# A two-layer gated cross-attention kernel: TensorE's pieces cut into half steps, gate and up signalled apart, and a new order for head and loop body

## The chip, the cores and the metric

One core of one Trainium2 chip. The metric is the device time of one execution of the kernel in microseconds (us). The kernel before was run three times and then once more under the profiler; both are in the table further down. Matrix multiplies run on TensorE (PE), its weight loads are listed as PEld, and the other engines are VectorE (DVE), ScalarE (ACT), GpSimd (POOL) and SyncE (SP), which here only issues DMAs.

## What is computed

The input is x (16 samples, 256 rows, 256 features), a context of 77 rows per sample and the weights of two layers. Each layer adds a cross-attention and a feed-forward, both gated:

```
x = x + tanh(g_xattn[0]) * attn0(layernorm(x), ctx)      # 16 heads of 16, mask, W_q W_k W_v W_o
x = x + tanh(g_ffn[0])   * ffn0(layernorm(x))            # 256 -> 704 (gate, up) -> 256
x = x + tanh(g_xattn[1]) * attn1(layernorm(x), ctx)      # 16 heads of 64, own layernorm, rope, biases
x = x + tanh(g_ffn[1])   * ffn1(layernorm(x))            # 256 -> 1024 -> 256
```

In `ffn0` every linear first quantizes its input and its weight to a 4-bit grid in blocks of 16 (maximum of a block / 6 as scale) and `h = silu(gate) * up`, quantized again before the down projection. In `ffn1` the hidden vector passes ten butterfly stages, an exact gelu, and ten more; the kernel multiplies these butterflies into the weights once, at its start, so that for each sample only two dense products and the gelu are left. All of it is float32.

## The kernel before

**Stages of a sample.** A sample of 256 rows is two tiles of 128 rows (t = 0, 1). The work of one sample is cut into named pieces. Those of the first layer begin with `a_`, those of the second with `b_`, and each engine has a function for its own part of a piece (nested functions in the blocks of `flamingo_kernel`):

- `a_T` transposes the normalised x, `a_q` projects it, `a_s0`, `a_s1` are the scores of a tile (TensorE), their maximum and subtraction (VectorE, `top`, lines 1503 and 1505), the exponential (ScalarE, line 774), sum and reciprocal (`a_m0`, `a_m1`, lines 1514, 1516) and the product with the reciprocal (GpSimd, `a_n0`, `a_n1`, line 614). `a_pt0`, `a_pt1` transpose the probabilities of a tile in three groups of 4, 4 and 2 chunks (`GROUPS`) into the banks A0 and A1 in turn, and ScalarE copies each group out. `a_o` multiplies with the values, `a_y0`, `a_y1` project and are added to x.
- `a_fT` transposes the quantized input of the feed-forward (quantized on VectorE by `a_fnm`, `a_fe`, `a_fr`). `a_gu0` to `a_gu3` compute gate (bank A0) and up (bank A1) for a quarter of the hidden values; ScalarE takes the tanh of A0 (line 808), VectorE combines it with both banks (lines 1585, 1588). `a_hq`, `a_he`, `a_hr` quantize h on VectorE, `a_hT` transposes it, `a_d` is the down projection.
- `b_T`, `b_q0` to `b_q3`, `b_s0`, `b_s1`, `b_pt0` to `b_pt7`, `b_o0` to `b_o3`, `b_y0`, `b_y1` are the same steps of the second attention; `b_q` goes through VectorE (line 1643) and GpSimd (lines 620, 621) for the rope. `b_fT`, `b_e0` to `b_e3` (expansion, then Gelu on ScalarE, line 842), `b_c0`, `b_c1` (contraction) are the second feed-forward.

**Order of the work.** The order on each engine is written out by hand in ten strings at the end of the file. `ORDER_PE`, `ORDER_DVE`, `ORDER_ACT`, `ORDER_POOL` and `ORDER_SP` give one body of the loop; a name such as `b_e0:2` means piece `b_e0` of the sample two behind. So a body works on three samples at once: it is the first part of sample i, the middle of i - 1 and the end of i - 2. `BEGIN_...` gives the head: everything that prepares weights, keys and values (`k1_0` to `k1_15`, `v1_0` to `v1_9`, `uA`, `dC` and so on), mixed with the pieces of samples 0 and 1 (`@1`). `schedule` writes out the head, then the bodies 0 to 2, runs a loop over the bodies 3 to 15, and writes out two more in which only the later samples are left. Bodies 2 to 15, fourteen of them, hold a full set of pieces.

**What ties the engines.** Each piece waits on semaphores that count finished pieces of other engines (`pe.wait_ge(a.pt, ...)`), and raises one of its own at its end. PSUM has two tiles of four banks: `psA` (called Sc[0] to Sc[3], for scores, `b_q` and `b_o`) and `psB` (A0, A1, B0, B1). SP issues, in the order of `ORDER_SP`, the loads of keys and values of a sample, the load of x of the next sample (`a_x`, line 509, possible once `x1` of the sample is there) and the store of a finished sample (`b_y`, line 561, which waits for `b_c1` on VectorE). ScalarE holds one table of functions at a time; an ACT_TABLE_LOAD stands in its order wherever the function asked for isn't in the table. Tanh never has one ahead of it, Exp after Gelu and Gelu after Exp do.

The waits of the gate and up step and of the transposes of the probabilities on TensorE, before:

```
pe.wait_ge(a.pn, T * i + t + 1)
for g, (m0, m1) in enumerate(GROUPS):
    n = len(GROUPS) * t + g
    if n >= 2:
        pe.wait_ge(a.pt, 2 * len(GROUPS) * i + n - 1)
```

Of the kernel before, what the change touches and what calls it, by code (L numbers as in the profile page):

```python
# [156 lines left out]
def flamingo_kernel(nc, x, ctxt, lens, mask, g_xattn, g_ffn, w_q0, w_k0, w_v0, w_o0, w_gate, w_up, w_down,  # L157
# [4 lines left out]
    with es:  # L162
# [698 lines left out]
        def _(pe):  # L861
# [330 lines left out]
            def b_q(g):  # L1192
                def piece(j):
                    if g == 0:
# [3 lines left out]
                    for e in range(2):  # L1198
                        for c in range(C):
                            last = mm(Sc[g][:, e * S:(e + 1) * S], wq1[:, c, g * 256 + e:(g + 1) * 256:2], xT_b[:, c, :],  # L1200
                                      c == 0, c == C - 1)
                    last.then_inc(b.q_ps, 1)
                return piece

            def b_s(t):
                def piece(j):
                    if t == 0:
                        pe.wait_ge(b.k_in, 32 * j + 32)
                        pe.wait_ge(b.q, G * j + G)
                    else:  # L1210
                        pe.wait_ge(b.sub, T * j + 1)
                    for r in range(4):
                        mm(Sc[r][:, 0:QH * K], onesb[32 * r:32 * r + 1, :], bc(lrow[32 * r:32 * r + 1, :], 1, QH), True, False)
                    for g in range(G):
# [42 lines left out]
            def b_e(n):  # L1257
                def piece(j):
                    if n == 0:
# [5 lines left out]
                    for m in (2 * n, 2 * n + 1):
                        for c in range(C):
                            last = mm((B1, B0)[n % 2][:, (m % 2) * S:(m % 2) * S + S], wexp[:, c, m * P:(m + 1) * P], xT_g[:, c, :],
                                      c == 0, c == C - 1)
                    last.then_inc(b.e_ps, 1)
                return piece  # L1270

            def b_c(t):
                def piece(j):
                    pe.wait_ge(b.g, 4 * j + 4)
                    for m in range(MF):
                        last = mm((B0, B1)[t][:, 0:D], gT[:, m, t * P:(t + 1) * P], wcon[:, m, :], m == 0, m == MF - 1)
                    last.then_inc(b.c2_ps, 1)
# [4 lines left out]
                          **{f"a_s{t}": a_s(t) for t in both}, **{f"a_pt{t}": a_pt(t) for t in both},  # L1282
                          **{f"a_y{t}": a_y(t) for t in both}, **{f"a_gu{n}": a_gu(n) for n in range(4)},
                          **{f"a_hT{t}": a_hT(t) for t in both}, **{f"a_d{t}": a_d(t) for t in both},
                          **{f"b_q{g}": b_q(g) for g in range(G)}, **{f"b_s{t}": b_s(t) for t in both},
# [492 lines left out]
```

## Time and profile before

| | us |
|---|---|
| three runs | 1380.14, 1385.72, 1388.91 (median 1385.72) |
| profiled execution, its own time | 1379.8 |
| its span, first to last instruction | 1377.7 |
| PE busy | 1290.1 |
| DVE busy | 1048.0 |
| ACT busy | 495.2 |
| POOL busy | 325.7 |

The profile is of one execution. Its time is 0.4% below the median of the three runs, so sums are made against 1379.8 us and carried over to the median. Busy time of PE counts an instruction to its modelled end, which lies after the next one's start. The distance of two starts is therefore the better measure of what a group of matmuls costs, and an idle time in square brackets understates a stall by the tail of the group before. A float32 matmul is two records in the trace; a transpose is one.

### The profile page before, as it was taken

The numbers are of one execution on the slowest core, as the hardware profiler recorded it, in microseconds if no ns is written. First come the engines' busy times: TensorE is split into PE (matmuls) and PEld (weight loads), VectorE is DVE, ScalarE is ACT, GpSimd is POOL, SyncE is SP. The second block draws the span as 40 slices with busy tenths as digits, with TensorE's granted clock in tenths as the row PEclk, the third lists the DMA queues.
The fourth block names the chain that finished last, engine by engine and source line by source line (L and its number), as shares of the span: only waits on it lengthen the run. The fifth ranks groups of instructions, "written<-read, shape, count | busy, mean of one in ns | idle before, by whom it ended". The sixth has DMA issues, their size and how long they took to land.

```text
span 1377.7 us, 24032 instructions
## 1 busy us (share of the span) xinstructions
PE 1290.1 (94%) x8852; PEld 977.3 (71%) x8852; DVE 1048.0 (76%) x2022; ACT 495.2 (36%) x900; POOL 325.7 (24%) x297
## 2 busy tenths in 40 slices
PE   6988997999999999999999999999999999999887
PEld 5564675677777777777768687777777777777665
DVE  5687887879787878787887878797878787878531
ACT  3441331333343434334343434333434343343231
POOL 0010013131413132232222221314141322322120
PEclk9899998999999999999999999999999999999989
DMA  8828340001010101010000101010101010100000
GB/s 210 210 61 188 119 133 22 13 1 43 1 41 0 40 1 30 11 30 11 22 19 0 41 0 41 0 41 0 41 0 40 1 30 11 30 11 17 10 9 8
DMA packets 95571, 52.92 MB, mean 38 GB/s; under 512 B 66321, under 2 KB 90177, under 8 KB 95282
## 3 DMA queue, kind: packets, MB, share of 16 engines
q1 hardware_dynamic: 91442, 49.26, 14.4%
q10 hardware_dynamic: 4096, 3.22, 0.8%
q8 instruction: 21, 0.34, 0.1%
q14 instruction: 12, 0.10, 0.0%
HBM read 32.28 MB, written 20.18 MB: 38 GB/s over the span
## 4 chain that ended last, share of the span: by engine, by line
PE 76%; DVE 6%; DMA 5%; ACT 5%; issue 4%; SPq 2%; POOL 1%; DVEq 0%; ACTq 0%; POOLq 0%
PE psB L863 45%; PE psA L863 23%; PE psB L866 7%; ACT AR L649 3%; DMA xa<-in_x 2%; DVE sm L1514 1%; ACT AR L774 1%; DMA scr_v<-v 1%; PE psA L866 1%; DMA xb<-in_L_xattn_W_v 1%; DMA kp<-scr_k 1%; DMA scr_v<-xb 1%; DVE xb L1520 1%; DVE nm L1503 0%; POOL AR L614 0%
## 5 line engine op out<-in xcount | busy, mean ns | idle before, releaser
L614 POOL TENSOR_TENSOR AR<-AR,rl 128x1232 f32<-128x1232 f32 x64 | 143.3, 2248 | 611.1 <-DVE rl L1516 611.1
L649 ACT ACTIVATE AR<-psB 77x512 f32<-77x512 f32 (+2 forms) x256 | 134.9, 565 | 174.6 <-PE psB L866 137.9
L866 PE MATMUL psB<-ident,AR 128*77 128x128 f32 (+2 forms) x1024 | 149.6, 285 | 29.2 <-ACT AR L649 11.6
L866 PEld LDWEIGHTS psB<-ident,AR 128*77 128x77 f32 (+2 forms) x1024 | 112.5, 145 | 77.8 <-ACT AR L649 35.6
L863 PE MATMUL psB<-wo,AR 128*128 128x256 f32 x640 | 149.0, 384 | 1.8
L863 PEld LDWEIGHTS psB<-wo,AR 128*128 128x128 f32 x640 | 117.9, 190 | 22.7 <-ACT AR L649 5.1
L863 PE MATMUL psB<-AR,wexp 128*128 128x256 f32 x512 | 120.9, 386 | 0.7 <-ACT AR L649 0.7
L808 ACT ACTIVATE AR<-psB 128x352 f32<-128x352 f32 x64 | 29.6, 463 | 255.0 <-PE psB L863 255.0
L774 ACT ACTIVATE AR<-AR 128x1232 f32<-128x1232 f32 x64 | 78.8, 1230 | 115.2 <-DVE AR L1505 114.9
L863 PE MATMUL psB<-wcon,AR 128*128 128x256 f32 x512 | 117.3, 382 | 1.3 <-ACT AR L842 0.9
L863 PE MATMUL psA<-xT_b,wq 128*128 128x256 f32 x512 | 113.2, 379 | 0.0
L1503 DVE TENSOR_REDUCE nm<-psA 128x16 f32<-128x1232 f32 x64 | 91.1, 1423 | 24.7 <-PE psA L863 24.7
L1643 DVE SCALAR_TENSOR_TENSOR AR<-psA,bq,rope 128x256 f32<-128x256 f32 x256 | 104.7, 475 | 6.4 <-PE psA L863 5.6
L863 PEld LDWEIGHTS psB<-wcon,AR 128*128 128x128 f32 x512 | 95.9, 190 | 18.5 <-ACT AR L842 3.7
L863 PEld LDWEIGHTS psB<-AR,wexp 128*128 128x128 f32 x512 | 97.1, 194 | 15.8 <-ACT AR L649 1.1
L863 PEld LDWEIGHTS psA<-xT_b,wq 128*128 128x128 f32 x512 | 100.3, 196 | 10.3 <-issue 0.2
L1514 DVE TENSOR_REDUCE sm<-AR 128x16 f32<-128x1232 f32 x64 | 91.5, 1430 | 4.1 <-ACT AR L774 4.0
L863 PE MATMUL psB<-wd_T,AR 128*128 128x256 f32 (+1 forms) x384 | 94.3, 387 | 0.0
L1505 DVE TENSOR_TENSOR AR<-psA,nm 128x1232 f32<-128x1232 f32 x64 | 92.2, 1441 | 2.2
L863 PE MATMUL psB<-wg_T,xT_a 128*128 128x352 f32 x256 | 89.3, 472 | 1.4 <-DVE AR L1588 0.7
L863 PE MATMUL psB<-wu_T,xT_a 128*128 128x352 f32 x256 | 87.4, 464 | 0.0
L863 PEld LDWEIGHTS psB<-wd_T,AR 128*128 128x128 f32 (+1 forms) x384 | 70.2, 189 | 19.0 <-issue 10.6
(163 smaller groups left out, 1986.3 us busy)
## 6 DMA issues: line engine op xcount, KB each, us to landing
scr_k<-AR SPq DMA_DIRECT2D x24, 308.0 KB, 2.8
v<-scr_v SPq DMA_DIRECT2D x16, 308.0 KB
kr<-scr_k SPq DMA_DIRECT2D x16, 308.0 KB, 3.6
xa<-in_x SPq DMA_DIRECT2D x16, 256.0 KB, 3.0
out<-XB SPq DMA_DIRECT2D x16, 256.0 KB, 2.2
scr_v<-v SPq DMA_DIRECT2D x12, 256.0 KB, 3.4
kp<-scr_k SPq DMA_DIRECT2D x16, 154.0 KB, 2.9
scr_v<-xb SPq DMA_DIRECT2D x6, 256.0 KB, 2.9
```

Of the source, the lines that this page charges most:

```text
L614: nc.gpsimd.tensor_tensor(p_[t], p_[t], bc(rl[:, t, :].rearrange("p (r h) -> p r h", r=4), 3, K), ALU.mult).then_inc(s.pn, 1)
L649: nc.scalar.activation(dst, src, ACT.Copy).then_inc(s, 1)
L774: nc.scalar.activation(p_(t), p_(t), ACT.Exp).then_inc(s.p, 1)
L808: nc.scalar.activation(th[:, n % 2, :], A0[:, 0:HB], ACT.Tanh, scale=0.5).then_inc(a.th, 1)
L863: return nc.tensor.matmul(out_, lhsT, rhs, start=start, stop=stop, skip_group_check=True)
L866: return nc.tensor.transpose(out_, in_, ident[0:rows, 0:rows])
L1503: st.did(V.tensor_reduce(out=m4, axis=AX_X, op=ALU.max, negate=True, in_=scores4))
L1505: V.tensor_tensor(p_[t], scores4, bc(m4, 3, K), ALU.add).then_inc(s.sub, 1)
L1514: st.did(V.tensor_reduce(out=sm[:, t, :].rearrange("p (r h) -> p r h", r=4), in_=p_[t], axis=AX_X, op=ALU.add))
L1520: V.scalar_tensor_tensor(out=dst, in0=bank[:, 0:D], scalar=tg[:, gate:gate + 1], in1=src, op0=ALU.mult, op1=ALU.add).then_inc(done, 1)
L1643: last = V.scalar_tensor_tensor(out=rt[:, g % 2, f], in0=Sc[g][:, e * S:(e + 1) * S], scalar=bq1[:, g, e:e + 1], in1=rope[:, r, :], op0=AL ...
```

## The change

1. TensorE's longer pieces are cut in two, so that the order can place the halves apart: `b_q` by its half, `b_s`, `b_y`, `b_c`, `a_d` by half of their sum, `b_e` into eight. The semaphore is raised after the second half alone, so the other engines see no difference. ScalarE and VectorE keep their whole pieces.
2. `a_gu` on TensorE becomes `a_g` and `a_u`. Gate raises a new semaphore `g_ps`, on which ScalarE's tanh waits, and up raises `gu_ps`, on which VectorE waits too.
3. `a_pt0` and `a_pt1` become six pieces `a_pt0` to `a_pt5`, a group each, on TensorE and on ScalarE. The wait for bank A0 (n = 0) is now on `hqT`, that for A1 (n = 1) on `x2`.
4. The ten strings of the order are new.

Core of the diff, without the strings:

```diff
+        self.g_ps = sem("a_g_ps")
...
-            def a_pt(t):
+            def a_pt(n):
+                t, (m0, m1) = n // len(GROUPS), GROUPS[n % len(GROUPS)]
...
-                    for g, (m0, m1) in enumerate(GROUPS):
...
+                    act.wait_ge(a.pt_ps, 2 * len(GROUPS) * i + n + 1)
...
-                    act.wait_ge(a.gu_ps, 4 * i + n + 1)
+                    act.wait_ge(a.g_ps, 4 * i + n + 1)
...
-                    if t == 0 and not (isinstance(i, int) and i == 0):
-                        pe.wait_ge(a.x2, T * i)
+                    if n < 2 and not (isinstance(i, int) and i == 0):
+                        pe.wait_ge((a.hqT, a.x2)[n], T * i)
...
-                    for w, bank in ((wg_T, A0), (wu_T, A1)):
-                        for c in range(C):
-                            last = mm(bank[:, 0:HB], xT_a[:, c, t * P:(t + 1) * P], w[:, c, hh * HB:(hh + 1) * HB],
-                                      c == 0, c == C - 1)
+                    for c in range(C):
+                        last = mm(A0[:, 0:HB], xT_a[:, c, t * P:(t + 1) * P], wg_T[:, c, hh * HB:(hh + 1) * HB], c == 0, c == C - 1)
+                    last.then_inc(a.g_ps, 1)
+                return piece
+
+            def a_u(n):
+                def piece(i):
+                    t, hh = n // 2, n % 2
+                    for c in range(C):
+                        last = mm(A1[:, 0:HB], xT_a[:, c, t * P:(t + 1) * P], wu_T[:, c, hh * HB:(hh + 1) * HB], c == 0, c == C - 1)
                     last.then_inc(a.gu_ps, 1)
...
-            def b_c(t):
+            def b_c(t, half):
                 def piece(j):
-                    pe.wait_ge(b.g, 4 * j + 4)
-                    for m in range(MF):
+                    if half == 0:
+                        pe.wait_ge(b.g, 4 * j + 4)
+                    for m in range(4 * half, 4 * half + 4):
...
+                    dve.wait_ge(a.gu_ps, 4 * i + n + 1)
```

`b_y`, `a_d`, `b_q`, `b_s` and `b_e` are cut in the manner of `b_c`. One line of the strings, of ScalarE's body:

```diff
-    "a_oT:0 b_fT:2 b_T:1 b_e0:2 a_fT:0 a_gu0:0 b_e1:2 a_gu1:0 b_e2:2 b_e3:2 b_s0:1 a_gu2:0 b_s1:1 a_gu3:0 b_pt0:1 "
+    "a_gu3:1 b_pt6:2 b_pt7:2 b_oT0:2 b_oT1:2 a_T:0 b_oT2:2 b_oT3:2 a_q:0 a_hT0:1 a_s0:0 a_hT1:1 b_fT:2 b_e0:2 "
```

The order on TensorE in the middle of a body, before, from the last group of the probabilities' transposes (`ident,AR`) over `a_o` (`AR,v`), `b_fT` (`ident,XB` into psB), `a_y` (`wo,AR`), `b_T` (`ident,XB` into psA) and `b_e0` (`AR,wexp`) to `b_q`:

```order
L866 MATMUL psB<-ident,AR 128x128 x2
L1118 REGISTER_ALU
L1119 ISA
L863 MATMUL psB<-AR,v 32x256 x16
L866 MATMUL psB<-ident,XB 128x128 x4
L863 MATMUL psB<-wo,AR 128x256 x4
L1184 REGISTER_ALU
L866 MATMUL psA<-ident,XB 128x128 x4
L863 MATMUL psB<-AR,wexp 128x256 x4
L863 MATMUL psA<-xT_b,wq 128x256 x16
```

The same place now, from `b_fT` to the first two of the four parts of `b_q`:

```order
L1268 ISA
L867 MATMUL psB<-ident,XB 128x128 x4
L864 MATMUL psB<-AR,wexp 128x256 x4
L867 MATMUL psB<-ident,AR 128x128 x8
L864 MATMUL psB<-AR,wexp 128x256 x2
L1195 REGISTER_ALU
L867 MATMUL psA<-ident,XB 128x128 x4
L864 MATMUL psB<-AR,wexp 128x256 x2
L1111 ISA
L867 MATMUL psB<-ident,AR 128x128 x2
L864 MATMUL psA<-xT_b,wq 128x256 x8
```

`b_e0` stands right behind `b_fT`, and the probabilities' transposes are spread between parts of `b_e` and `b_q`.

ScalarE in the loop body, before, from the last two copies of the probabilities over the copies `a_oT`, `b_fT`, `b_T` to the Gelu of `b_e0` (line 842), `a_fT`, a tanh and the Gelu of `b_e1`:

```order
L649 ACTIVATE AR<-psB 128x512 x2
L824 ACTIVATE xT_b<-psA,lnb,lng 128x256 x2
L842 ACT_TABLE_LOAD
L842 ACTIVATE AR<-psB,bexp 128x256 x2
L649 ACTIVATE xT_a<-psB 128x512
L805 ISA
L808 ACTIVATE AR<-psB 128x352
L842 ACTIVATE AR<-psB,bexp 128x256 x2
```

ScalarE now, from the copy `b_fT` over the Gelu of `b_e0`, the copy `a_pt0`, the Exp of `a_s1` (line 775) and the copy `b_T` to `a_pt1`:

```order
L650 ACTIVATE AR<-psB 128x512
L843 ACT_TABLE_LOAD
L843 ACTIVATE AR<-psB,bexp 128x256 x2
L791 ISA
L650 ACTIVATE AR<-psB 128x4x128
L774 REGISTER_ALU
L775 ACT_TABLE_LOAD
L775 ACTIVATE AR<-AR 128x4x308
L825 ACTIVATE xT_b<-psA,lnb,lng 128x256 x2
L791 REGISTER_ALU
L650 ACTIVATE AR<-psB 128x4x128
```

An Exp stands now between the first Gelu and the other three, and a body has four table loads, two to Gelu and two to Exp, where it had two.

SP at the start of a body, before (kp are the keys of the first layer, kr and lrow those of the second):

```order
L517 DMA kp<-scr_k 128x4x77
L509 ISA
L509 DMA xa<-in_x 128x2x256
L547 ISA
L548 ISA
L548 DMA kr<-scr_k 128x8x77
L549 REGISTER_ALU
L549 DMA lrow<-scr_l 128x77
```

and now:

```order
L549 ISA
L549 DMA kr<-scr_k 128x8x77
L550 REGISTER_ALU
L550 DMA lrow<-scr_l 128x77
L517 REGISTER_ALU
L518 ISA
L518 DMA kp<-scr_k 128x4x77
L510 ISA
L510 DMA xa<-in_x 128x2x256
```

The load of x, which came second behind the store of the finished sample, is now fourth.

## Rows read from the trace of the kernel before

**Rows 1.** The page: busy time by engine, share of the span and instructions.

```profile
PE 1290.1 (94%) x8852; PEld 977.3 (71%) x8852; DVE 1048.0 (76%) x2022; ACT 495.2 (36%) x900; POOL 325.7 (24%) x297
```

**Rows 2.** Windows: stretch, busy us (count) PE PEld DVE ACT POOL, PEclk, DMA, GB/s.

```profile
0.00:47.00 47.00, 33.94 (x121) 23.88 (x122) 23.28 (x61) 19.11 (x37) 2.96 (x7) 0.93 0.83 220
...
209.50:253.30 43.80, 35.33 (x264) 26.02 (x265) 34.30 (x72) 9.60 (x17) 11.69 (x12) 0.84 0.06 15
...
545.80:618.90 73.10, 70.79 (x520) 54.50 (x520) 58.78 (x112) 27.48 (x51) 19.99 (x18) 1.00 0.08 19
1278.80:1327.40 48.60, 42.41 (x310) 35.73 (x308) 25.49 (x50) 11.87 (x23) 11.88 (x13) 0.93 0.02 7
```

**Rows 3.** Timeline of PE in one body: start, length, operation [idle before <-releaser].

```profile
545.79 0.65 PE L866 MATMUL psB<-ident,xn_a 128*128 128x128 f32 x4
...
564.46 2.95 PE L863 MATMUL psB<-wd_T,AR 128*128 128x256 f32 x12
568.08 1.09 PE L866 MATMUL psB<-ident,AR 128*128 128x128 f32 x8 [0.68 <-DVE xb L1520]
...
572.25 1.93 PE L863 MATMUL psB<-AR,v 128*32 128x256 f32 x32 [0.55 <-ACT AR L649]
...
574.89 1.99 PE L863 MATMUL psB<-wo,AR 128*128 128x256 f32 x8
...
578.89 7.07 PE L863 MATMUL psA<-xT_b,wq 128*128 128x256 f32 x32
...
596.39 1.91 PE L863 MATMUL psA<-kr,AR 32*128 32x77 f32 x64
...
613.53 1.15 PE L866 MATMUL psB<-ident,AR 128*77 128x128 f32 x8 [0.25 <-ACT AR L649]
...
616.65 1.08 PE L863 MATMUL psA<-AR,v 77*64 77x256 f32 x8
...
618.92 0.65 PE L866 MATMUL psB<-ident,xn_a 128*128 128x128 f32 x4 [0.16 <-DVE xn_a L1493]
```

**Rows 4.** Timeline of ACT in the same body.

```profile
546.48 0.60 ACT L649 ACTIVATE xT_a<-psB 128x512 f32<-128x512 f32 x1
...
555.55 1.23 ACT L774 ACTIVATE AR<-AR 128x1232 f32<-128x1232 f32 x1 [3.40 <-DVE AR L1505]
...
577.36 1.02 ACT L824 ACTIVATE xT_b<-psA,lnb,lng 128x256 f32<-128x256 f32 x2 [1.96 <-PE psA L866]
578.40 1.28 ACT L842 ACT_TABLE_LOAD   x1
579.69 0.84 ACT L842 ACTIVATE AR<-psB,bexp 128x256 f32<-128x256 f32 x2
```

**Rows 5.** Timeline of DVE in the same body.

```profile
554.08 1.44 DVE L1505 TENSOR_TENSOR AR<-psA,nm 128x1232 f32<-128x1232 f32 x1
...
577.45 0.75 DVE L1484 BATCH_NORM_STATS2 st_f<-x 128x6 f32<-128x256 f32 x2
...
579.51 0.73 DVE L1564 TENSOR_SCALAR xn_a<-x,mv_f,rs_f 128x256 f32<-128x256 f32 x2 [0.82 <-POOL rs_f L580]
...
583.47 0.69 DVE L1324 TENSOR_TENSOR AR<-AR 128x512 f32<-128x512 f32 x1
...
585.53 4.91 DVE L1643 SCALAR_TENSOR_TENSOR AR<-psA,bq,rope 128x256 f32<-128x256 f32 x12
```

**Rows 6.** Timeline of SP and DVE at the seam to the next body.

```profile
610.85 0.43 SPq L561 DMA_DIRECT2D out<-XB  x1
...
612.69 0.47 SPq L509 DMA_DIRECT2D xa<-in_x  x1
613.45 0.55 SPq L548 DMA_DIRECT2D kr<-scr_k  x1
...
615.68 0.75 DVE L1484 BATCH_NORM_STATS2 st_a<-xa 128x6 f32<-128x256 f32 x2 [0.48 <-DMA xa<-in_x]
```

**Rows 7.** Timeline of PE in the tail.

```profile
1298.34 1.11 PE L866 MATMUL psB<-ident,XB 128*128 128x128 f32 x4 [4.50 <-DVE XB L1493]
```

More of the change, by code:

```diff
@@ L849, in _ @@
                            **{f"b_s{t}": scores(b, lambda t: pbf[:, t, :], t) for t in range(T)},
-                           **{f"a_pt{t}": a_pt(t) for t in range(T)},
+                           **{f"a_pt{n}": a_pt(n) for n in range(2 * len(GROUPS))},
                            **{f"b_pt{n}": pt(b, ptB, B0, B1, n, n % T, n // T) for n in range(8)},
@@ L1190, in b_T, with b_q @@
                 x_T(xn_b, Sc[0]).then_inc(b.T_ps, 1)
-            def b_q(g):
+            def b_q(g, e):
                 def piece(j):
-                    if g == 0:
+                    if g == 0 and e == 0:
                         if isinstance(j, int) and j == 0:
@@ L1197, in piece, with b_s @@
                         pe.wait_ge(b.xT, j + 1)
[L1198 to L1202, printed above, removed]
+                    for c in range(C):
+                        last = mm(Sc[g][:, e * S:(e + 1) * S], wq1[:, c, g * 256 + e:(g + 1) * 256:2], xT_b[:, c, :], c == 0, c == C - 1)
+                    if e:
+                        last.then_inc(b.q_ps, 1)
                 return piece
-            def b_s(t):
+            def b_s(t, half):
                 def piece(j):
[L1207 to L1214, printed above, removed]
+                    if half == 0:
+                        if t == 0:
+                            pe.wait_ge(b.k_in, 32 * j + 32)
+                            pe.wait_ge(b.q, G * j + G)
+                        else:
+                            pe.wait_ge(b.sub, T * j + 1)
+                        for r in range(4):
+                            mm(Sc[r][:, 0:QH * K], onesb[32 * r:32 * r + 1, :], bc(lrow[32 * r:32 * r + 1, :], 1, QH), True, False)
+                    for g in (2 * half, 2 * half + 1):
                         for e in range(2):
@@ L1218, in piece @@
                                           kr[32 * r:32 * r + 32, g, e, :], False, e == 1)
-                    last.then_inc(b.s_ps, 1)
+                    if half:
+                        last.then_inc(b.s_ps, 1)
                 return piece
@@ L1240, in b_o, with b_y @@
                 return piece
-            def b_y(t):
+            def b_y(t, half):
                 def piece(j):
-                    pe.wait_ge(b.pt, 8 * j + 8)
-                    for m in range(M1):
+                    if half == 0:
+                        pe.wait_ge(b.pt, 8 * j + 8)
+                    for m in range(4 * half, 4 * half + 4):
                         if m % 2 == 0:
@@ L1248, in piece @@
                         last = mm((B0, B1)[t][:, 0:D], oT1[:, m, t * P:(t + 1) * P], wo1[:, m, :], m == 0, m == M1 - 1)
-                    last.then_inc(b.y_ps, 1)
+                    if half:
+                        last.then_inc(b.y_ps, 1)
                 return piece
@@ L1262, in piece @@
                             pe.wait_ge(pre_ev, E["end"])
-                    if n >= 2:
+                    if n >= 2 and m % 2 == 0:
                         pe.wait_ge(b.g, 4 * j + n - 1)
[L1265 to L1269, printed above, removed]
+                    for c in range(C):
+                        last = mm((B1, B0)[n % 2][:, (m % 2) * S:(m % 2) * S + S], wexp[:, c, m * P:(m + 1) * P], xT_g[:, c, :],
+                                  c == 0, c == C - 1)
+                    if m % 2:
+                        last.then_inc(b.e_ps, 1)
                 return piece
-            def b_c(t):
+            def b_c(t, half):
                 def piece(j):
-                    pe.wait_ge(b.g, 4 * j + 4)
-                    for m in range(MF):
+                    if half == 0:
+                        pe.wait_ge(b.g, 4 * j + 4)
+                    for m in range(4 * half, 4 * half + 4):
                         last = mm((B0, B1)[t][:, 0:D], gT[:, m, t * P:(t + 1) * P], wcon[:, m, :], m == 0, m == MF - 1)
-                    last.then_inc(b.c2_ps, 1)
+                    if half:
+                        last.then_inc(b.c2_ps, 1)
                 return piece
@@ L1281, in _ @@
             schedule(pe, BEGIN_PE, ORDER_PE, {"a_T": a_T, "a_q": a_q, "a_fT": a_fT, "b_T": b_T, "b_fT": b_fT, "a_o": a_o,
[L1282 to L1285, printed above, removed]
+                          **{f"a_s{t}": a_s(t) for t in both}, **{f"a_pt{n}": a_pt(n) for n in range(2 * len(GROUPS))},
+                          **{f"a_y{t}": a_y(t) for t in both}, **{f"a_g{n}": a_g(n) for n in range(4)}, **{f"a_u{n}": a_u(n) for n in range(4)},
+                          **{f"a_hT{t}": a_hT(t) for t in both}, **{f"a_d{t}{h}": a_d(t, h) for t in both for h in range(2)},
+                          **{f"b_q{g}{e}": b_q(g, e) for g in range(G) for e in range(2)}, **{f"b_s{t}{h}": b_s(t, h) for t in both for h in range(2)},
                           **{f"b_pt{n}": b_pt(n) for n in range(8)}, **{f"b_o{g}": b_o(g) for g in range(G)},
-                          **{f"b_y{t}": b_y(t) for t in both},
-                          **{f"b_e{n}": b_e(n) for n in range(4)}, **{f"b_c{t}": b_c(t) for t in both}},
+                          **{f"b_y{t}{h}": b_y(t, h) for t in both for h in range(2)},
+                          **{f"b_e{m}": b_e(m) for m in range(MF)}, **{f"b_c{t}{h}": b_c(t, h) for t in both for h in range(2)}},
                      {"kT": kT, "k0": k0, "v0": v0p, "kN": kN, "bc": bf_bc, "uT": up_T, "g": fp4_T(0, raw_g, "g"), "u": fp4_T(1, raw_u, "u"),
```

59 lines of the change are left out of this document (29 added, 30 removed), and 46 rows, old and new, of tables (BEGIN_ACT, BEGIN_DVE, BEGIN_PE, ORDER_ACT).

## The prediction

> **What bounds the kernel now.** I read the page first, then windows, then the timelines of one body engine by engine. The page shows TensorE busy 94% of the span and the next engine, VectorE, 76% [rows 1]. The window on one body, 73.1 us from one `a_T` to the next, shows PE at 70.8 us with the clock at full speed (1.00, 2.4 GHz), VectorE at 58.8, ScalarE at 27.5 and DMA at 0.08 [rows 2]. So TensorE sets the pace. A new order can't shorten its matmuls; it can only fill or open the holes between them. Fourteen full bodies are 1024 us of the 1378, hence 0.1 us in a body is 1.4 us.
>
> **Holes of a body now.** A float32 matmul of 256 columns costs 0.43 us (`b_q`: 16 matmuls, 32 records, 7.07 us less a tail of 0.16), a transpose 0.11 (8 of them take 0.44 more than 4) [rows 3]. By starts: `a_d1` has issued its last record at 567.25 (564.46 + 2.95 - 0.16) and the transposes of the probabilities start at 568.08: 0.83. Those 20 transposes cost 2.2 but `a_o` starts only 4.17 later: 1.97 lost, since banks A0 and A1 are copied out by ScalarE before they are reused. `a_o` and `b_fT` (1.86 + 0.44) end at 574.55, `a_y0` starts at 574.89: 0.34. In `b_pt` 0.25, before `a_T` about 0.2. Together **3.6 us a body** [rows 3].
>
> **The change, part by part.** No arithmetic is added. Halves cost nothing in themselves (same matmuls, a semaphore at the end of the second); if each of the some ten new seams cost PE a register wait it would be bounded by 0 and by the 0.16 of a record's tail, and I take 0, since consecutive pieces follow one another without idle in the rows. The gate signal lets tanh start one `a_u` (1.2 us) earlier; it was not what PE waited for, and it now covers a placement where `b_c` or `b_pt` stands between. The value of the change is thus in the order. I walk the new body with the old durations.
>
> (a) The holes around `a_pt`, 0.83 + 1.97 + 0.34 = 3.1 us, go: every group now has a part of `b_e` or `b_q` (0.43 to 3.5 us) behind it, more than a copy of 0.6 [rows 3, 4].
>
> (b) `b_e0` now stands right behind `b_fT`. A copy starts 0.69 after its transposes start (545.79 to 546.48), takes 0.60, and the hand-over 0.05: 1.34, of which 0.44 are the transposes. **+0.9**, with nothing to cover it [rows 3, 4].
>
> (c) `b_q` waits for the copy `b_T`. In ScalarE's order this stands behind Gelu of `b_e0`, copy `a_pt0`, a table load to Exp and the Exp of `a_s1`. From the end of `b_e1`: 0.84 + 0.5 (a copy behind another instruction) + 1.28 + 1.23 + 1.02 + 0.2 for hand-overs = 5.1 us [rows 4]. PE has `a_pt0`, `a_pt1`, `b_e2`, `b_T`, `b_e3`, `a_pt2` meanwhile: 10 transposes in groups and 4 more, 1.5, and four matmuls, 1.7: 3.3. **+1.8.** VectorE's side of this is shorter: from `a_d1` the residual 0.4, statistics 1.2, `a_s1` 2.9, normalising 0.7, 5.3 with hand-overs, so `b_T` is about 0.85 late and lies inside the 1.8. Without the table load the hole would be 0.85.
>
> (d) The second half of the scores, `b_s1`, waits for VectorE's subtraction of `b_s0`, which is queued behind `b_q3`, `a_y`, the statistics and the quantizing. From the end of `b_q`: 4.91/3 = 1.64, two residuals of 0.41, 2.06 (577.45 to 579.51, with the wait for POOL), 3.96 (579.51 to 583.47), 2 x 1.44 = 2.9, hand-overs 0.2: 11.6 [rows 5]. PE has four matmuls of `a_y`, eight of `b_e`, eight of `b_c`: 8.6, and `b_s0` 2.05, with 0.2 where scores and matmuls change over: 10.9 [rows 3]. **+0.7.**
>
> (e) `a_g0` right behind `a_fT`: as (b), **+0.9**. `a_fT` itself waits for quantizing's last part, 2.06 (583.47 to 585.53), while PE runs `b_s1`, 2.05: nothing [rows 3, 5].
>
> (f) At the seam the load of x is issued behind two more DMAs. Now: store issued 610.85, x issued 612.69, landed and used 615.68, `a_T` 618.92, in all 8.07. To it come two DMAs at 0.76 each and `a_hr0` between the statistics and `a_T`, three instructions of 704 columns, 2.7 by 0.69 for 512 columns: 12.3 us [rows 5, 6]. PE's own stretch was 7.9 and gains `b_pt6`, `b_pt7` and three `b_o` at 1.0 each: 11.9 to 12.0 [rows 3]. **+0.3.** What is queued behind a late x: on VectorE `a_hr0`, `a_gu3`, `a_nm`, and on those `a_T`.
>
> Sum 0.9 + 1.8 + 0.7 + 0.9 + 0.3 = 4.6 against 3.6: **+1.0 us a body, +14 us for fourteen**. Bounds: if (d) and (f) vanish and (c) falls to 0.85, 2.65, which is -13 us; if each of the six is 0.2 longer, +31 us.
>
> **Table loads.** ScalarE has four in a body instead of two, 2.6 us more on an engine with 45 us to spare; only the one in (c) lies on the path. The row shows 1.28 us, with the Gelu 0.01 behind it [rows 4]. The Trainium skill (ScalarE: Activation LUTs, What ACT_TABLE_LOAD costs) adds to a load of 1283 ns a drain of 1380 ns for each switch of set; by it (c) would be 1.38 longer and the loop 19 us. The row disagrees, and the sum goes without it.
>
> **Head.** Order matters there too, and holes are large: in 209.5 to 253.3 PE is busy 35.3 of 43.8 us at a clock of 0.84, in the first 47 us 33.9 at 0.93 [rows 2]. The new head puts the transposes of the normalised context ahead of the broadcast products that wait for DMAs, and `b_q` of sample 0 among the transposes of sample 1. Walking it, the same holes of VectorE (scores back to back without filler) come back near the end; I get 7 us less, between 16 less and 5 more, half of the 13 + 8.5 us that stand open in these two windows being the nearest measure of what can be won.
>
> **Tail.** `b_fT` waited 4.50 us because VectorE did both residuals first [rows 7]; the new order puts `b_fst` and `b_fnm` ahead of `a_d1`, so about 4 go, 0.9 of (b) come back, and the clock, 0.93 in this window after the wait [rows 2], gives 1 to 2: -5.5, between -8 and -2.
>
> **Sum:** +14 - 7 - 5.5 = +1.5 us on 1379.8, 1381.3 for the profiled execution. That one lay 5.9 us under the median of the runs, so 1387 us for the median.
>
> **Rivals.**
> 1. *The filler works better than the walk* (faster). VectorE catches up at (d) and (f), which have a margin of only 0.3 to 0.7, and the Exp slips forward: 2.65 us a body, -13, with head and tail -12.5: -26, 1360 us. For it: DMA and VectorE have 14 us of slack in a body [rows 2]. Against: (b) and (e) depend on no slack.
> 2. *The load of x takes over the seam* (slower). It is queued behind the second layer's keys, which were behind it. PE gets there some 0.3 us before the path of (f), so it decides from the first further delay on, and all of it counts fourteen times: at 1.5 us later (two more issue distances), +21: 1408 us. Against: x takes 3.0 us from issue to use now, and the DMA share is low.
> 3. *A switch of table costs its drain on this path*: 1.38 us more in (c), +19: 1406 us. Only if the Exp behind a load behaves otherwise than the Gelu of rows 4.
> 4. *The change doesn't do what it says*: the six groups still wait one for another, because ScalarE's copies `a_pt1` to `a_pt5` stand behind that Exp. `a_pt3` and `a_pt4` then lose up to 1 us a body, inside the slower half of the range: +14, 1401 us.
>
> **Chances.** Forecast 0.47, rival 1 0.25, rival 2 0.13, rival 3 0.05, rival 4 0.10. A measurement of this kernel tells about 1% (14 us). The forecast's own range is 1372 to 1400; to the sides go rival 1 and the worse head, hence 1362 to 1408. Faster by over 1%: rival 1 and a little of the forecast's edge, 0.28. Slower by over 1%: rivals 2 and 3 and most of rival 4, 0.26. Within: 0.46.
>
> **What would show it.** In the new profile a body from `a_T` to `a_T` of 74.1 us. PE idle of about 0.7 (brackets) before the first `AR,wexp` group and before the first `wg_T` group of a body, released by ScalarE copies; 1.5 before the first `xT_b,wq`, released by line 825; 0.5 before `b_s1`, released by VectorE's subtraction; four loads of 1.28 in a body. None before the probabilities' transposes. First full body starting about 7 us earlier, `b_fT` in the tail with under 1 us of wait. A body under 73.1 us makes the loop part wrong; one over 75 would point to rival 2 if `a_T` waits over 1 us, or to 3 if the hole at `xT_b,wq` exceeds 2.5.

## The result, and where the loss came from

The changed kernel runs in 1402.45 us (median of four runs, 1399.45 to 1403.51) against 1385.07 before in the same session: ratio 1.0112 [1.0078, 1.0146], slower by 1.1%. The forecast was 1387 (1362 to 1408), with a change too small to measure as the likeliest case (0.46); slower by over 1% had 0.26. So 1402.45 lies inside the range, but outside the forecast's own part of it (1372 to 1400), in the room left for the slower rivals. The profiled execution took 1399.45 us (span 1397.6), where the sum of the prediction gave 1381.3.

The page after: busy time, and the chain that ended last by engine, and then the chain of the kernel before.

```profile
PE 1281.4 (92%) x8852; PEld 981.3 (70%) x8852; DVE 1030.8 (74%) x2022; ACT 529.5 (38%) x928; POOL 332.8 (24%) x297
...
PE 61%; DVE 15%; issue 8%; ACT 5%; DMA 4%; SPq 4%; POOL 2%; DVEq 0%; POOLq 0%; ACTq 0%
```

```profile
PE 76%; DVE 6%; DMA 5%; ACT 5%; issue 4%; SPq 2%; POOL 1%; DVEq 0%; ACTq 0%; POOLq 0%
```

TensorE has as many instructions as before and is busy 9 us less, in a span 20 us longer [rows 1]: no work was added, so the time is idle time of TensorE, and in four bodies a lower clock, as shown further down. The chain says what stands in it: its part on TensorE is 61% where it was 76%, and VectorE, the DMAs and SP hold 23% where they held 13%.

Windows after: the head's first 47 us, its end, one body from `a_T` to `a_T`, the tail (columns as in [rows 2]).

```profile
0.00:47.00 47.00, 34.86 (x128) 24.36 (x129) 23.51 (x62) 21.64 (x43) 2.97 (x7) 0.92 0.81 213
209.50:253.30 43.80, 35.12 (x295) 25.77 (x295) 34.49 (x70) 11.26 (x20) 12.13 (x12) 0.83 0.08 19
555.79:630.43 74.64, 69.80 (x520) 54.48 (x521) 57.58 (x112) 29.88 (x51) 20.58 (x18) 1.00 0.08 19
1300.00:1349.00 49.00, 45.49 (x342) 36.76 (x340) 29.31 (x56) 14.98 (x27) 11.81 (x13) 1.00 0.03 7
```

The body shown takes 74.64 us against 73.13 [rows 2, 3]. Over 13 bodies the mean is 75.06 ((1231.03 - 255.32) / 13) against 73.13 ((1204.07 - 253.33) / 13). The balance of the 20 us between the two spans: the first full body starts 2.0 later (255.32 for 253.33), 13 bodies give +25, and from the last `a_T` to the end it is 166.6 instead of 173.6, so -7.

One body after on PE, rows with a hole and their neighbours.

```profile
555.79 0.65 PE L867 MATMUL psB<-ident,xn_a 128*128 128x128 f32 x4 [1.40 <-DVE xn_a L1511]
...
574.99 0.66 PE L867 MATMUL psB<-ident,XB 128*128 128x128 f32 x4
576.34 1.99 PE L864 MATMUL psB<-AR,wexp 128*128 128x256 f32 x8 [0.69 <-ACT AR L650]
578.16 1.04 PE L867 MATMUL psB<-ident,AR 128*128 128x128 f32 x8
579.04 1.03 PE L864 MATMUL psB<-AR,wexp 128*128 128x256 f32 x4
580.58 0.65 PE L867 MATMUL psA<-ident,XB 128*128 128x128 f32 x4 [0.52 <-DVE XB L1511]
...
581.94 0.38 PE L867 MATMUL psB<-ident,AR 128*128 128x128 f32 x2
583.20 3.73 PE L864 MATMUL psA<-xT_b,wq 128*128 128x256 f32 x16 [0.88 <-ACT xT_b L825]
...
600.66 3.72 PE L864 MATMUL psB<-wcon,AR 128*128 128x256 f32 x16
604.94 0.31 PE L864 MATMUL psA<-lrow,onesb 1*128 1x308 bf16 x4 [0.56 <-DVE AR L1523]
...
606.99 0.66 PE L867 MATMUL psB<-ident,xn_a 128*128 128x128 f32 x4
608.33 1.45 PE L864 MATMUL psB<-wg_T,xT_a 128*128 128x352 f32 x4 [0.69 <-ACT xT_a L650]
...
626.12 2.81 PE L864 MATMUL psA<-AR,v 77*64 77x256 f32 x24
630.43 1.11 PE L867 MATMUL psB<-ident,xn_a 128*128 128x128 f32 x4 [1.50 <-DVE xn_a L1511]
631.33 3.02 PE L864 MATMUL psB<-wo,AR 128*128 128x256 f32 x8
```

What to see: no hole is left at the probabilities' transposes (`ident,AR`, six groups), where 3.1 us stood [rows 3]. By starts, the new holes are 0.91 before `b_e0` (576.34 - 574.99 - 0.44), 0.67 before `b_T`, 1.04 before `b_q`, 0.84 before `b_s1` and 0.90 before `a_g0`. One at `a_T` is added. The last row is slower than the same work elsewhere: its four matmuls (eight records) take 2.86 us to the next start instead of 1.73, and the granted clock is 0.62 between 631.33 and 634.30.

The seam on SP and on VectorE after, for [rows 6].

```profile
617.59 0.42 SPq L562 DMA_DIRECT2D out<-XB  x1
...
620.94 0.47 SPq L510 DMA_DIRECT2D xa<-in_x  x1
```

```profile
624.52 0.75 DVE L1502 BATCH_NORM_STATS2 st_a<-xa 128x6 f32<-128x256 f32 x2 [2.37 <-DMA xa<-in_x]
...
629.56 0.73 DVE L1511 TENSOR_SCALAR xn_a<-xa,mv_a,ra_a 128x256 f32<-128x256 f32 x2
```

From the store's issue (617.59) x is issued after 3.35, as worked out. It is used 3.58 later (before: 2.99), VectorE needs 5.04 to `xn_a`, and `a_T` starts at 630.43: 12.84 us. VectorE idles 2.37 of them ahead of `st_a`, with `a_hr0`, which needs nothing of x, queued behind it. The other bodies say the same: where x is used 3.14 us after its issue, the idle before `a_T` is 1.05 (brackets), at 3.68 it is 1.59, and at 4.58 it is 2.56. The mean over 13 bodies is 1.43.

### The profile page after: what moved, and what is told of

It reads as the page before. It is cut to its first block, busy times and chain, and to the rows that moved or that the text cites. A ratio compares the mean times of both kernels' runs of the same rounds, so it can differ in the third digit from the quotient of the medians.

```text
span 1397.6 us, 24122 instructions
## 1 busy us (share of the span) xinstructions
PE 1281.4 (92%) x8852; PEld 981.3 (70%) x8852; DVE 1030.8 (74%) x2022; ACT 529.5 (38%) x928; POOL 332.8 (24%) x297
## 4 chain that ended last, share of the span: by engine, by line
PE 61%; DVE 15%; issue 8%; ACT 5%; DMA 4%; SPq 4%; POOL 2%; DVEq 0%; POOLq 0%; ACTq 0%
PE psB L864 35%; PE psA L864 19%; PE psB L867 6%; DMA xa<-in_x 3%; DVE AR L1523 2%; DVE nm L1521 2%; DVE AR L1662 2%; ACT L775 1%; ACT AR L650 1%; ACT xT_b L825 1%; DVE AR L1342 1%; DVE AR L1344 1%; POOL rs_f L581 1%; DVE am L1323 1%; DVE AR L1333 1%
## 5 line engine op out<-in xcount | busy, mean ns | idle before, releaser
L864 PE MATMUL psB<-wo,AR 128*128 128x256 f32 x640 | 157.2, 391 | 0.0
L867 PE MATMUL psB<-ident,AR 128*77 128x128 f32 (+2 forms) x1024 | 143.9, 279 | 6.3 <-DVE XB L1538 3.3
L867 PEld LDWEIGHTS psB<-ident,AR 128*77 128x77 f32 (+2 forms) x1024 | 121.4, 146 | 37.8 <-issue 7.3
L864 PE MATMUL psA<-xT_b,wq 128*128 128x256 f32 x512 | 126.5, 391 | 14.0 <-ACT xT_b L825 14.0
L864 PEld LDWEIGHTS psB<-wo,AR 128*128 128x128 f32 x640 | 121.6, 196 | 21.7 <-issue 6.2
L864 PE MATMUL psB<-AR,wexp 128*128 128x256 f32 x512 | 124.0, 387 | 11.0 <-ACT AR L650 11.0
L864 PEld LDWEIGHTS psA<-xT_b,wq 128*128 128x128 f32 x512 | 96.9, 199 | 32.6 <-ACT xT_b L825 16.4
L843 ACT ACTIVATE AR<-psB,bexp 128x256 f32<-128x256 f32 x128 | 53.8, 472 | 93.4 <-PE psB L864 93.2
```

The lines of the kernel that those rows point to most:

```text
L843: last = nc.scalar.activation(gT[:, m, :], (B1, B0)[n % 2][:, (m % 2) * S:(m % 2) * S + S], ACT.Gelu, bias=bexp[:, m:m + 1])
L864: return nc.tensor.matmul(out_, lhsT, rhs, start=start, stop=stop, skip_group_check=True)
L867: return nc.tensor.transpose(out_, in_, ident[0:rows, 0:rows])
```

## Experiments

The kernel before, measured again beside these kernels, has medians of 1384.4 to 1385.7 us. All ratios are against it. Bodies are means over 13. All kernels but one (named there) have the new code, and only strings are edited.

**Does the seam hold the loss?** The changed kernel with the keys `kp` and x first again, as in the kernel before:

```diff
 ORDER_SP = (
-    "b_k:1 a_k:0 a_x:0 b_v:1 a_v:0 b_y:2 ")
+    "a_k:0 a_x:0 b_k:1 b_v:1 a_v:0 b_y:2 ")
```

> The changed kernel with SP's loads back in the old order (keys of layer one and x ahead of the keys of layer two). Theory: the late x is the seam's hole; x then is used 1.5 to 2.1 us earlier, the 1.4 us idle before a_T falls under 0.3, and the drops of the clock behind that hole go too: 1.9 us less in each of 14 bodies, 1402 to 1374 us (1370 to 1379). Rival (VectorE's quantizing at the seam, not the load, is late): the idle before a_T stays over 1 us and the time over 1395.

Measured 1377.6 us, 0.9956 [0.993, 0.9982]: 24.9 less than the changed kernel, from this alone. Body 73.07. The same stretch of this kernel, on SP, VectorE and PE:

```profile
612.57 0.43 SPq L562 DMA_DIRECT2D out<-XB  x1
...
614.41 0.47 SPq L510 DMA_DIRECT2D xa<-in_x  x1
```

```profile
617.54 0.75 DVE L1502 BATCH_NORM_STATS2 st_a<-xa 128x6 f32<-128x256 f32 x2 [0.40 <-DMA xa<-in_x]
```

```profile
623.85 0.66 PE L867 MATMUL psB<-ident,xn_a 128*128 128x128 f32 x4
624.34 1.89 PE L864 MATMUL psB<-wo,AR 128*128 128x256 f32 x8
626.07 1.89 PE L864 MATMUL psB<-xT_a,wq 128*128 128x256 f32 x8
```

With nothing to wait for, `a_T` comes 11.28 us after the store's issue: this is TensorE's own stretch. The other holes are unchanged (0.69, 0.51, 0.88 in brackets). So 12.84 - 11.28 = 1.56 us stood open at the seam of the changed body. The mean body is 1.99 shorter than that of the changed kernel (75.06): about 1.5 is the hole (the mean of 1.43 and the tail that brackets leave out), and 0.49 is time at a lower clock, which follows below.

**What does the Exp behind the table load cost?** ScalarE alone:

```diff
-    "a_gu3:1 b_pt6:2 b_pt7:2 b_oT0:2 b_oT1:2 a_T:0 b_oT2:2 b_oT3:2 a_q:0 a_hT0:1 a_s0:0 a_hT1:1 b_fT:2 b_e0:2 "
-    "a_pt0:0 a_s1:0 b_T:1 a_pt1:0 a_pt2:0 a_pt3:0 a_pt4:0 a_pt5:0 b_e1:2 a_oT:0 b_e2:2 b_e3:2 b_s0:1 a_fT:0 a_gu0:0 "
+    "a_gu3:1 b_pt6:2 b_pt7:2 b_oT0:2 b_oT1:2 a_T:0 b_oT2:2 b_oT3:2 a_q:0 a_hT0:1 a_s0:0 a_hT1:1 b_fT:2 a_pt0:0 "
+    "a_s1:0 b_T:1 a_pt1:0 a_pt2:0 a_pt3:0 a_pt4:0 a_pt5:0 b_e0:2 b_e1:2 a_oT:0 b_e2:2 b_e3:2 b_s0:1 a_fT:0 a_gu0:0 "
```

> The changed kernel with ScalarE's Gelu of b_e0 moved behind a_pt5, so that a body has two table loads again. Theory: the idle before b_q falls from 0.88 to about 0.1 and a body by 0.8 to 1.0, but the seam stays tied to VectorE and SP, which follow b_c1, so that most of it is passed on: 1389 us (1386 to 1396). Rival (loads cost nothing, VectorE's chain to b_s1 eats the gain): idle before b_s1 grows by the same 0.8 and the time stays at 1400 to 1404.

Measured 1388.8 us, 1.0029 [0.9998, 1.0061], body 73.84. The hole before `b_q` is gone; the one at the seam stays, 0.6 to 1.9, and in three of the 13 bodies the lower clock still follows it.

> Both edits. Theory: the savings add, about 40 us off: 1362 us (1358 to 1370), faster than the kernel before. Rival (both end at the same VectorE chain): not below the better of the two single ones by more than 4 us.

Both edits together: 1366.47 us, 0.9867 [0.9808, 0.9927], body (1199.91 - 260.33) / 13 = 72.28. Its ScalarE and its PE in the place in question:

```profile
574.01 1.23 ACT L775 ACTIVATE AR<-AR 128x1232 f32<-128x1232 f32 x1 [0.44 <-DVE AR L1523]
```

```profile
574.75 0.65 PE L867 MATMUL psA<-ident,XB 128*128 128x128 f32 x4 [0.51 <-DVE XB L1511]
...
576.11 0.38 PE L867 MATMUL psB<-ident,AR 128*128 128x128 f32 x2
576.51 3.73 PE L864 MATMUL psA<-xT_b,wq 128*128 128x256 f32 x16
```

The Exp is released by VectorE and no longer by a load, and `b_q` follows its transposes at once. From `a_T` to `a_fT` a body is 50.35 us instead of 51.20: 0.85 saved out of a load of 1.28. The Exp now waits 0.44 for VectorE, and that part of the load had been hidden.

**Is the code or the order at work?** The new code, with the old strings written in the new, smaller pieces (the diff is against the kernel before):

```diff
-    "b_o1:2 b_pt6:2 b_pt7:2 a_T:0 b_o2:2 a_q:0 b_o3:2 a_hT0:1 a_s0:0 b_y0:2 a_d0:1 a_s1:0 a_hT1:1 b_y1:2 a_d1:1 "
-    "a_pt0:0 a_pt1:0 a_o:0 b_fT:2 a_y0:0 a_y1:0 b_T:1 b_e0:2 b_q0:1 b_q1:1 b_q2:1 b_q3:1 a_fT:0 b_e1:2 a_gu0:0 "
...
+    "b_o1:2 b_pt6:2 b_pt7:2 a_T:0 b_o2:2 a_q:0 b_o3:2 a_hT0:1 a_s0:0 b_y00:2 b_y01:2 a_d00:1 a_d01:1 a_s1:0 "
+    "a_hT1:1 b_y10:2 b_y11:2 a_d10:1 a_d11:1 a_pt0:0 a_pt1:0 a_pt2:0 a_pt3:0 a_pt4:0 a_pt5:0 a_o:0 b_fT:2 a_y0:0 "
...
```

> The changed code with the old order written in the new pieces, head and body. Theory: halves and the extra signals cost nothing; the transposes of the probabilities no longer wait for the last a_d1 residual (a_pt0's wait is on hqT), which gives back 0.6 of the 0.83 us: 1379 us (1374 to 1385). Rival (more waits and register instructions on PE cost time by themselves): 1390 or more.

Measured 1380.72 us, 0.9965 [0.9937, 0.9994], body 72.75: 0.38 less than before. Its PE at the probabilities' transposes:

```profile
572.50 1.09 PE L867 MATMUL psB<-ident,AR 128*128 128x128 f32 x8 [0.44 <-ACT AR L650]
573.84 0.44 PE L867 MATMUL psB<-ident,AR 128*128 128x128 f32 x2 [0.25 <-ACT AR L650]
574.83 1.93 PE L864 MATMUL psB<-AR,v 128*32 128x256 f32 x32 [0.55 <-ACT AR L650]
```

The weaker wait of the first group removes the hole ahead of them (0.68 in [rows 3]). The holes between them stay and grow by 0.35, as from the first transpose to `a_o` it is now 4.52 us (from 570.31) and not 4.17, so about 0.3 is kept. So the code is worth 4 to 5 us by itself and costs nothing; the loss lies in the strings.

**Can the remaining holes be filled?** Both kernels start from the one with both edits. First the two groups `a_pt0`, `a_pt1` between `b_fT` and `b_e0`:

```diff
-    "b_fT:2 b_e0:2 b_e1:2 a_pt0:0 a_pt1:0 b_e2:2 b_T:1 b_e3:2 a_pt2:0 b_q00:1 b_q01:1 b_q10:1 b_q11:1 a_pt3:0 "
+    "b_fT:2 a_pt0:0 a_pt1:0 b_e0:2 b_e1:2 b_e2:2 b_T:1 b_e3:2 a_pt2:0 b_q00:1 b_q01:1 b_q10:1 b_q11:1 a_pt3:0 "
```

> e3_both with a_pt0 and a_pt1 put between b_fT and b_e0 on TensorE, so that 0.9 us of transposes cover the copy. Theory: the 0.69 idle before b_e0 goes, but b_T hangs on VectorE's chain from the last a_d, so the 0.51 before b_T grows to about 1.2 and the body stays at 72.2: 1366 us (1363 to 1369). Rival (each hole counts by itself): the body falls to 71.3 and the time to about 1354.

Measured 1367.37 us, 0.9865 [0.9828, 0.9903]. The 0.69 before `b_e0` is gone, and it comes back one step later:

```profile
568.18 0.66 PE L867 MATMUL psB<-ident,XB 128*128 128x128 f32 x4
...
569.54 2.83 PE L864 MATMUL psB<-AR,wexp 128*128 128x256 f32 x12
573.77 0.65 PE L867 MATMUL psA<-ident,XB 128*128 128x128 f32 x4 [1.39 <-DVE XB L1511]
```

The filler adds no time, as `b_T` waits for VectorE's chain from `a_d1` in either case. This hole of 1.39 stands in the bodies from 300 to 1200 us, and the granted clock is 1.00 there. Then half of `b_c` between `a_fT` and `a_g0`:

```diff
-    "b_c00:2 b_c01:2 b_s10:1 b_s11:1 a_fT:0 a_g0:0 a_u0:0 b_c10:2 a_g1:0 a_u1:0 b_c11:2 a_g2:0 b_pt0:1 b_pt1:1 "
+    "b_c00:2 b_c01:2 b_s10:1 b_s11:1 a_fT:0 b_c10:2 a_g0:0 a_u0:0 a_g1:0 a_u1:0 b_c11:2 a_g2:0 b_pt0:1 b_pt1:1 "
```

> e3_both with b_c10 put between a_fT and a_g0. Theory: the 0.69 before a_g0 goes, and a_g1 then waits 0.7 to 1.0 for VectorE's a_gu0, which is queued behind b_s1: the body stays, 1366 us (1363 to 1370). Rival (holes count by themselves): 1354.

Measured 1373.02 us, 0.9907 [0.987, 0.9944], body 72.78: a miss, slower by 6.5 us where at most 4 was allowed for.

```profile
602.72 1.35 PE L864 MATMUL psB<-wg_T,xT_a 128*128 128x352 f32 x4
...
606.49 1.45 PE L864 MATMUL psB<-wg_T,xT_a 128*128 128x352 f32 x4 [1.24 <-DVE AR L1607]
```

`a_g1` needs bank A0, which VectorE reads in `a_gu0`. The half step had been its cover; 0.69 was exchanged for 1.24.

**Did the new head do anything?** The kernel with both edits, with the old five `BEGIN_` strings in the new pieces (the start of PE's is shown):

```diff
-    "kT k0 v0 kN a_T bc k1_0 g v1_0 v1_1 a_q uT v1_2 v1_3 v1_4 dC uA k1_1 uB v1_5 k1_2 a_s0 a_s1 k1_3 a_pt0 a_pt1 u "
+    "kT k0 v0 uT bc a_T kN g k1_0 v1_0 a_q v1_1 dC a_s0 k1_1 a_s1 k1_2 uA k1_3 a_pt0 a_pt1 a_pt2 uB a_pt3 a_pt4 "
```

> e3_both's loop body with the head of the kernel before, written in the new pieces. Theory: the new head gained nothing (first a_T of a full body at 255 us against 253 with two b_o still open), so 1366 us (1361 to 1371). Rival (the new head saves the 7 us that the prediction gave it): 1373 or more.

Measured 1366.55 us, 0.9848 [0.9809, 0.9887], the same as with the new head (1366.47). The first full body starts at 261.56 and 260.33. Over the profiles of all kernels here it starts between 255.3 and 260.3 with the new head and between 253.3 and 261.6 with the old: that spread is wider than any gain by the new order.

**Does the SP order alone make the old kernel slower?** This one has the old code: the kernel before, with one string of the new.

```diff
-    "a_k:0 a_x:0 b_k:1 b_v:1 a_v:0 b_y:2 ")
+    "b_k:1 a_k:0 a_x:0 b_v:1 a_v:0 b_y:2 ")
```

> The kernel before with nothing changed but SP's order, taken from the changed kernel: x of the next sample behind the keys of layer two. Theory: x lands 1.5 to 2.1 us later, and since a_T already waited 0.2 us all of it shows at the seam: 1.4 to 2.0 us a body and some drops of the clock, 1385 to 1410 (1403 to 1415). Rival (the late x matters only with the new VectorE order, which has a_hr0 behind the statistics): under 1390.

Measured 1443.07 us, 1.0395 [1.0339, 1.0451], body 77.46. The direction was right, the size missed by 28 us and more. Its PE after the seam:

```profile
642.06 0.97 PE L866 MATMUL psB<-ident,xn_a 128*128 128x128 f32 x4 [2.28 <-DVE xn_a L1493]
...
644.87 3.78 PE L863 MATMUL psB<-xT_a,wq 128*128 128x256 f32 x8
648.59 1.30 PE L863 MATMUL psA<-AR,v 77*64 77x256 f32 x8
```

The hole is about 2.2. Behind it the four matmuls (eight records) of `a_q` take 3.72 us to the next start, twice the 1.73 that four matmuls take at full speed, and `a_T` to `a_fT` is 43.24 instead of 40.01. Nine of the 13 bodies lose 2.9 to 3.3 us in this way, and one 1.6. That is 2.3 us a body on the mean, so the clock cost as much as the hole, and this share is what the expectation lacked.

**Is it x that is late, or VectorE's order behind x?** Three kernels answer this. In the first x stays fourth, and `a_hr0` moves into VectorE's wait for it:

```diff
 ORDER_DVE = (
-    "a_st:0 a_hr0:1 a_gu3:1 a_nm:0 a_hq1:1 a_he1:1 a_hr1:1 a_s0:0 b_y0:2 a_m0:0 a_d0:1 b_y1:2 b_fst:2 b_fnm:2 a_d1:1 "
+    "a_hr0:1 a_st:0 a_gu3:1 a_nm:0 a_hq1:1 a_he1:1 a_hr1:1 a_s0:0 b_y0:2 a_m0:0 a_d0:1 b_y1:2 b_fst:2 b_fnm:2 a_d1:1 "
```

> The changed kernel with one move on VectorE: a_hr0 (three instructions of 704 columns, 2.7 us) stands ahead of a_st, so that it runs in the 2.37 us in which VectorE waits for x, and no longer between x and a_T; the load of x stays fourth. Theory (hole before a_T = landing of x plus the VectorE work behind it; the clock falls because of that hole): path from x to a_T falls by 2.4 us, the hole of 1.2 to 1.6 us goes with x as late as before, the clock stays up and the time is that of the kernel with the old SP order, 1378 (1373 to 1386). Rival (it is the queue of DMAs itself that costs, by contention with other transfers or the late keys): holes stay somewhere in the first 10 us of a body, 1390 or more.

Measured 1378.55 us (ten runs), 0.9948 [0.9922, 0.9975], body 73.08: the same as with the old SP order, with x as late as in the changed kernel.

```profile
620.59 0.75 DVE L1502 BATCH_NORM_STATS2 st_a<-xa 128x6 f32<-128x256 f32 x2
...
623.01 0.74 DVE L1511 TENSOR_SCALAR xn_a<-xa,mv_a,ra_a 128x256 f32<-128x256 f32 x2
```

`st_a` has no idle ahead of it, and `xn_a` comes 2.42 us after it instead of 5.04. In the second, x is third:

```diff
-    "b_k:1 a_k:0 a_x:0 b_v:1 a_v:0 b_y:2 ")
+    "b_k:1 a_x:0 a_k:0 b_v:1 a_v:0 b_y:2 ")
```

> The changed kernel with the loads of x and of the first layer's keys exchanged on SP: x third behind kr and lrow, instead of fourth. Theory: x is issued one distance (0.76 us) earlier, so the hole of 1.4 us before a_T shrinks to 0.6 to 0.7: 11 us over 14 bodies, and the clock falls in fewer bodies, 0 to 7 us more: 1388 (1383 to 1393), half way between the changed kernel and the old SP order. Rival (the landing time depends on being behind the keys kp, whose small rows hold the queue): the whole difference of 25 us comes back, 1378.

Measured 1389.53 us (ten runs), 1.0019 [0.9989, 1.0048], body 73.93, with a hole at `a_T` of 0.1 to 1.4 and no body at a lower clock. `xa` is issued at 618.66 and used at 622.30, 3.64 later, with `kp` now behind it. So the longer landing does not need `kp` ahead of x. The third has the first's edit and ScalarE's `b_e0` behind `a_pt5`:

> The first kernel of this call with ScalarE's b_e0 behind a_pt5 as well (two loads of a body instead of four). Theory: seam closed on VectorE and the Exp without a table load are worth the same as seam closed on SP and that Exp: 1367 (1362 to 1374) with x still fourth in SP's queue. Rival: with the late x some hole stays, 1378 or more.

Measured 1366.63 us, 0.9851 [0.9786, 0.9917], body 72.21. This and the kernel with both edits are the best versions, 18 to 19 us under the kernel before and 36 under the changed one.

## Why the prediction was right and wrong

The time fell inside the range, but the sum did not put it there. The loop cost about twice what was summed (25 us for 13 in 13 bodies) and the gain of the head did not come; only the width kept for the slower rivals holds the result. Step by step, with the letters of the prediction:

- **(a) holes around the probabilities' transposes, -3.1**: right. None is left.
- **(b), (e) +0.9 each**: 0.91 and 0.90 by starts. That a copy's round trip is paid in full where nothing stands between was right.
- **(c) +1.8**: 0.67 before `b_T` and 1.04 before `b_q`, 1.71. Without the load the first remains, 0.67 where I had 0.85.
- **(d) +0.7**: 0.84, of which up to 0.2 is the change from matmuls to scores.
- **(f) the seam, +0.3: this step failed.** Two of its terms were wrong. The path was worked out as 12.3 and measured 12.84, since x was used 3.58 us after its issue and not 3.0 (3.1 to 4.6 over the bodies). And TensorE's stretch was taken as 11.9 to 12.0 and measured 11.28. I had added `b_pt6`, `b_pt7` and one of three `b_o`, which all stood ahead of `a_T` already, and had left out the quarter of gate and up that now follows `b_c1`. By size that cancels (4.0 added, 4.1 true). What didn't is that the four pairs of `b_pt`, 4.6 us before by their starts, with a hole of 0.25, take 3.7 now, since other pieces cover ScalarE's copies. So the hole was 1.56, five times what was said. The two errors do not weigh the same: as the path sets the end of the body, only its 0.54 lengthens it (74.1 + 0.54 = 74.64, the body shown). The shorter work of TensorE was simply not used, about 0.7 us a body.
- **The clock** was no term of the loop. In four of the 13 bodies `a_T` to `a_fT` took 52.75 to 52.9 instead of 51.20: 1.6 each, 0.49 on the mean, and it comes to the 0.54.
- **The head, -7: failed.** The first body started 2.0 later, with two `b_o` more behind it (1.0 each by [rows 3]), so the gain was about 0. For the 7 us the prediction shows only how much stood open [rows 2], and no row of the walk that found them. The new order only changed what waited for what: PE after, in the head:

```profile
38.85 11.46 PE L864 MATMUL psA<-AR 8*128 8x512 f32 x16 [1.88 <-DMA AR<-in_L_ffn_down_weights]
...
203.66 1.12 PE L867 MATMUL psA<-ident,XB 128*128 128x128 f32 x4 [2.77 <-DVE XB L1511]
206.04 5.82 PE L864 MATMUL psA<-xT_b,wq 128*128 128x256 f32 x16 [1.26 <-ACT xT_b L825]
...
228.24 0.45 PE L864 MATMUL psA<-lrow,onesb 1*128 1x308 bf16 x4 [4.34 <-DVE AR L1523]
228.47 3.54 PE L864 MATMUL psA<-kr,AR 32*128 32x77 f32 x64
```

- **The tail, -5.5**: right in kind, -7 with the last full body in it. `b_fT` follows at once where it waited 4.50 [rows 7]. The clock is 1.00 for 0.93 in the windows shown, but over the whole stretch from the last `a_T` to the end only 0.95 for 0.93:

```profile
1319.54 0.66 PE L867 MATMUL psB<-ident,XB 128*128 128x128 f32 x4
1320.89 2.86 PE L864 MATMUL psB<-AR,wexp 128*128 128x256 f32 x12 [0.69 <-ACT AR L650]
```

The account: the loop +25 for a forecast of +13 in 13 bodies, the head +2 for -7, the tail with the last body -7 for -4.5 (-5.5 and +1.0). The misses are 12, 9 and -2.5, together 18.5 us, and 1381.3 + 18.5 is the measured execution within half a microsecond.

**Rivals.** Rival 2, the load of x at the seam, is what happened: `a_T` waits over 1 us. But its price was named for a further delay of 1.5 us; the delay was 0.6, and the rest of its effect came by the clock. The mean body is over 75 us too (75.06), which was the other half of its sign. Rival 1 is refuted: it needed (d) and (f) at nothing and (c) at 0.85, and they are 0.84, 1.56 and 1.71. Rival 4 is refuted, no group waits. Rival 3 is refuted by ScalarE's rows, after:

```profile
579.71 1.28 ACT L775 ACT_TABLE_LOAD   x1
581.01 1.23 ACT L775 ACTIVATE AR<-AR 128x1232 f32<-128x1232 f32 x1
```

The Exp starts 0.02 us after the load's end, the hole before `b_q` is 1.04 where this rival's sign was one over 2.5, and taking the load off the path gave 0.85 us a body, less than the load by itself. The Trainium skill (ScalarE: Activation LUTs, What ACT_TABLE_LOAD costs) has 1283 ns for the load, with which the trace agrees, and 1380 ns of drain, which no row here shows.

**What stays open.** Why x takes longer where it is issued behind `kr` and `lrow`. By the medians of the pages it lands 3.5 us after its issue in the changed kernel and 3.7 where it is third, against 3.0 in the kernel before and 2.9 in the new code with the old SP order, where it stands behind `kp` alone. `kr` is twice the size of `kp` (308 to 154 KB on the page), so queueing behind its bytes would fit, but no run separates size from count. And why the clock falls in some bodies and not in others: in the changed kernel the holes of 1.22, 1.49, 1.50 and 2.56 were followed by it, and those of 1.52 and 1.59 were not, nor were the 1.39 before `b_T` and the 1.24 before `a_g1` of the two kernels with moved fillers. So size alone does not decide. That the clock falls no more when the seam's hole is closed is shown: by either edit all 13 bodies took 51.2 us from `a_T` to `a_fT`.

## What to carry to other kernels

Where a new order moves a load that once fitted closely behind the work before it, walk both sides of that meeting point with the same care: which pieces stand on the fast side, counted from the order itself, and what is queued in front of the wait on the engine that uses the load. Work that needs nothing of a late transfer belongs ahead of the wait for it and not behind: here one such move was worth as much as an earlier issue. And keep a switch of table off the path between two waiting engines: 0.85 of the 3.1 us that the finer pieces had won in a body went there.

## What the runs showed of the hardware

A hole of 1.2 to 2.9 us in an otherwise full TensorE can cost its own length again. After the seam's hole the granted clock fell to its lower level (1.2 GHz) for a few microseconds, at 1.6 us a time in four of 13 bodies of the changed kernel, and at 2.9 to 3.3 in nine of 13 where the hole was about 2.2. One string of a queue's order thus cost the kernel before 57 us (4.0%), and by the trace less than half of it is idle time: 2.0 us more of hole a body, 2.3 of clock. The holes of 0.5 to 0.9 us within a body never brought it on in the loop, and neither did those of 1.39 and 1.24 of the moved fillers (clock 1.00 over 300 to 1200 us in the kernels without a hole at the seam). What tells the one kind of hole from the other no run here shows.
